# Low halves of the output weights made on GpSimd, spread over pairs of heads

## The edit

The four splits leave VectorE. GpSimd does each of them in two operations: behind its scalings of head 2, 4, 6 or 8 it multiplies the raw chunk by 64 in place, and behind those of head 3, 5, 7 or 9 it subtracts the high half from it and writes the low half. GpSimd's loop over the heads of this phase is unrolled for the first 12, as those of the other engines are.

```diff
+                def split_beside(h):
+                    c = 8 + h // 2
+                    if h in (2, 4, 6, 8):
+                        pool.wait_ge(s["w_hi"], c + 1)
+                        pool.tensor_scalar(raw(c), raw(c), SW, 1.0, ALU.mult, ALU.mult).then_inc(s["w_scaled"], 1)
+                    elif h in (3, 5, 7, 9):
+                        pool.wait_ge(s["w_scaled"], c - 8)
+                        pool.tensor_tensor(split_dst(c, LO), raw(c), split_dst(c, HI), ALU.subtract).then_inc(s["w_lo"], 1)
+
+                if b == 0:
+                    some_first(pool, scaled, 1, split_beside)
+                else:
+                    heads(pool, scaled)
...
                     if at(h, *norm):
                         ln_norm(ph + 1, (2 * norm.index(h), 2 * norm.index(h) + 1), False)
-                    if ph == 1 and at(h, 3, 5, 7, 9):
-                        split_lo(9 + (h - 3) // 2)
```

More of the change, by code:

```diff
@@ L187, in attention_block @@
             qi_mm qi_hi qi_lo logit_mm relu_ok acc_ok q_mm q_hi q_lo score_mm sm_ok exp_ok rec_ok
-            ph_hi ph_lo pt_in recs_ok pv_mm o_hi o_lo wo_mm wo_t x2_ok ga_in dchain mask_ok pscale seen pseen spseen zero_ok zero_st""".split()
+            ph_hi ph_lo pt_in recs_ok pv_mm o_hi o_lo wo_mm wo_t x2_ok ga_in dchain mask_ok w_scaled pscale seen pseen spseen zero_ok zero_st""".split()
         s = {n: sem("a_" + n) for n in names}
@@ L475, in scaled @@
                         pool.tensor_scalar(erecs[:, t:t + 1], erec[:, t:t + 1], SP_, 1.0, ALU.mult, ALU.mult).then_inc(s["recs_ok"], 1)
-                heads(pool, scaled)
+                def split_beside(h):
[10 more added lines that the diff above has]
+                    heads(pool, scaled)
         @block.scalar
```

## The program it belongs to

```python
scores = jnp.einsum('bthd,btkd->bhtk', q, k_sel) * hd ** (-0.5)
p = jax.nn.softmax(scores, axis=-1)
o = jnp.einsum('bhtk,btkd->bthd', p, v_sel)
return o.reshape(B, S, H * hd) @ wo        # H = 16, hd = 128, wo: 2048 x 512
```

## The kernel as it stood

| | |
|---|---|
| time, median of 3 runs | 1828.57 us (1826.61 to 1832.46) |
| the profiled execution: its time, its span | 1828.09 us, 1826.3 us |
| PE busy | 1770.0 us (97%) |
| VectorE (DVE) busy | 1381.5 us (76%) |
| ScalarE (ACT) busy | 993.9 us (54%) |
| GpSimd (POOL) busy | 366.5 us (20%) |
| split of one `wo` chunk, VectorE, L733, x4 | 2.28 us each, starts 184.2 to 251.1 us |

### Profiler output for the unedited kernel

How to read it: one execution, slowest core, us unless ns; L and a number is a source line. 1 busy time by engine, 2 the same in 40 slices (tenths; PEclk the granted TensorE clock), 3 DMA queues, 4 the chain that set the end, 5 groups by cost and what they waited for, 6 DMA issues and landing times. The chain is left out here.

```text
span 1826.3 us, 40055 instructions
## 1 busy us (share of the span) xinstructions
PE 1770.0 (97%) x13200; PEld 1087.4 (60%) x13200; DVE 1381.5 (76%) x2986; ACT 993.9 (54%) x2012; POOL 366.5 (20%) x610
## 2 busy tenths in 40 slices
PE   7997999999999999999999999999999999999998
PEld 3444555555565555646645444888888887884443
DVE  5788887868778787788857454777777777777986
ACT  5545766246671576618844334666666666663332
POOL 0000000000000000001100771332323233224660
PEclk9998999999999999999999999999999999999999
DMA  9941433133331333326628885788888888867983
GB/s 366 396 155 29 105 59 70 46 81 71 60 57 50 85 59 69 72 75 116 110 82 191 299 279 180 267 295 300 292 293 287 301 291 294 297 214 258 306 273 129
DMA packets 277259, 331.34 MB, mean 181 GB/s; under 512 B 194216, under 2 KB 195752, under 8 KB 270000
## 3 DMA queue, kind: packets, MB, share of 16 engines
q1 hardware_dynamic: 253104, 189.66, 36.8%
q0 software_dynamic: 24064, 140.52, 21.6%
HBM read 216.87 MB, written 67.13 MB: 155 GB/s over the span
## 5 line engine op out<-in xcount | busy, mean ns | idle before, releaser
L475 POOL TENSOR_SCALAR erec<-erec 128x1 f32<-128x1 f32 x256 | 48.7, 190 | 857.3 <-DVE erec L922 855.9
L1866 DVE SCALAR_TENSOR_TENSOR wp<-raw,wp 128x2816 f16<-128x2816 f32 (+1 forms) x90 | 199.7, 2219 | 19.8 <-ACT wp L1669 19.8
L645 ACT ACTIVATE probs<-probs,nmx 128x512 f32<-128x512 f32 (+3 forms) x256 | 141.0, 551 | 81.2 <-DVE nmx L938 81.2
L2136 PE MATMUL fb<-tiles,wp 128*128 128x256 f16 (+1 forms) x1728 | 169.6, 255 | 0.0
L1669 ACT ACTIVATE wp<-raw 128x2816 f16<-128x2816 f32 (+1 forms) x90 | 165.5, 1839 | 3.4 <-DMA raw<-in_w13s 3.2
L2152 PE MATMUL fb<-wp,rhp 128*128 128x512 f16 (+3 forms) x864 | 163.9, 343 | 0.0
L2136 PEld LDWEIGHTS fb<-tiles,wp 128*128 128x128 f16 x1728 | 144.7, 98 | 16.0
L1871 DVE SCALAR_TENSOR_TENSOR wp<-raw,wp 128x1536 f16<-128x1536 f32 (+1 forms) x92 | 114.5, 1245 | 48.6 <-ACT wp L1674 48.4
L1726 ACT ACTIVATE rhp<-rhf 128x256 f16<-128x256 f32 (+1 forms) x144 | 54.8, 381 | 174.9 <-DVE rhf L1942 174.9
L857 DVE SCALAR_TENSOR_TENSOR small<-rl,iw,small 128x128 f32<-128x128 f32 x240 | 124.6, 545 | 14.7 <-ACT rl L588 14.7
L1041 PE MATMUL pair<-kiT,qiT 128*128 128x128 f16 (+3 forms) x624 | 108.2, 300 | 19.3 <-DVE qiT L963 9.8
(11 more groups left out here) (318 smaller groups left out, 3580.7 us busy)
## 6 DMA issues: line engine op xcount, KB each, us to landing
raw<-in_w13s SPq DMA_DIRECT2D x42, 512.0 KB, 5.4
sorted_scratch<-zrow SPq DMA_DIRECT2D x20, 1024.0 KB, 13.3
tiles<-sorted_scratch SPq DMA_DIRECT2D x32, 512.0 KB, 4.8
expert_scratch<-later SPq DMA_DIRECT2D x32, 512.0 KB, 3.7
raw<-in_w2s SPq DMA_DIRECT2D x44, 256.0 KB, 3.3
xt<-in_x SPq DMA_DIRECT2D x20, 256.0 KB, 4.1
oT<-in_wqi SPq DMA_DIRECT2D x4, 1024.0 KB, 7.8
wo<-in_wmod SPq DMA_DIRECT2D x4, 1024.0 KB, 10.6
```

What stands on the lines that cost most here:

```text
L645: act.activation(probs[:, span(t)], probs[:, span(t)], ACT.Exp, scale=-1.0, bias=nmx[:, t:t + 1], accum_out=esum[:, t:t + 1]).then_inc(s[" ...
L1866: dve.scalar_tensor_tensor(out=wp13[:, slot, LO, 0:width], in0=raw13[:, slot, 0:width], scalar=SW, in1=wp13[:, slot, HI, 0:width], op0=ALU ...
L2136: ins = pe.matmul(HB[u][ct][0:m, g, 0:w], wp13[:, u, a, a0:a0 + m], xT[:, u, c * KT + k, 0:w], start=(n == 0), stop=(n == 11))
```

## A guess before measuring

The prediction took a tight ring of PE, ScalarE and VectorE to set the pace, with VectorE deciding: 11.8 us lost waiting for GpSimd, less 3.8 gained, net +8. It predicted 1837 us, range 1826 to 1843.

## On the chip

The edit cost 0.83% of the run time.

| | before | after |
|---|---|---|
| time, median | 1828.08 us (1826.61 to 1832.46, 6 runs) | 1843.88 us (1841.84 to 1844.84, 6 runs) |
| ratio to before, 95% interval | | 1.0083 (1.0072 to 1.0093), which is 13 to 17 us |
| profiled execution: time, span | 1828.09 us, 1826.3 us | 1843.69 us, 1841.8 us |
| VectorE busy | 1381.5 us | 1388.5 us |
| GpSimd busy | 366.5 us | 393.3 us |

VectorE lost four splits of 2.28 us and yet has 7.0 us more busy time: some operation of it became longer.

The account below looks back on a forecast made before the run.

Parts of the forecast that it names:

- The direction and the mechanism: VectorE's four low-half operations on the probabilities wait for GpSimd's operation to end; slower by over 0.3%, chance 0.58.
- The gain of the removal: Four 2.28 us splits leave VectorE; odd heads fall from 11.52 to 10.56 us at best, at most 3.8 us.
- The scalings cost nothing: In heads 3, 5, 7, 9 GpSimd's one-input pass makes VectorE lose 1.2 us each, which those heads have room for.
- The subtraction was priced: GpSimd's subtraction estimated at 3.5 us as two passes; VectorE loses about 2.95 us in heads 4, 6, 8, 10.
- the sum: Over the heads: 4 x 2.95 = 11.8 us lost to VectorE's wait, less 3.8 gained, net +8.
- The other way: VectorE and GpSimd read side by side: 3.8 us won, about 1.5 given back in head 10, 1826.3 us; within 0.3% 0.38.

## Looking back

### Why the prediction was right in direction and too small

**The direction and the mechanism held.** The prediction said that GpSimd's operations would not make its own scalings late, but would hold up VectorE's four low-half operations on the probabilities, whose operands both lie in SBUF, until they ended. The main cause of the slowdown is just this. The kernel turns in a ring of bodies, one for each head, and four of them, 4, 6, 8 and 10, hold a subtraction on GpSimd (the forecast calls them heads 4, 6, 8 and 10). In each of these the first of the four operations took 4.04 to 4.06 us instead of 0.75 and ended half a microsecond behind the subtraction. With fills in the place of the same GpSimd operations, 3.55 us long, which write SBUF and read nothing, all four together took their old 1.94 us. With the subtraction started later in the body, another operation with two SBUF operands, the first addition to the index scores, took 3.78 us instead of 0.34 in bodies 4, 6 and 8. Operations with one operand in PSUM kept their old 0.69 us: in bodies 5 and 7 one began in the midst of GpSimd's scaling; those that overlapped a subtraction had begun up to 0.17 us before it. The Trainium skill, "SBUF — State Buffer", section "Who interferes with whom", states that a VectorE instruction with two SBUF inputs contends with a GpSimd instruction that reads SBUF and not with one that only writes; these runs agree on both halves, with 4.04 against 0.75 us and with 1.94 us beside the fills.

**The gain of the removal was sized a little low.** The prediction allowed 3.8 us at most for taking four splits of 2.28 us off VectorE, all of it in the four bodies that held a split. With the splits gone and nothing in their place, those four took 3.75 us less, and the four between and behind them another 0.74 us that the prediction left out. Bodies 3 to 12 together took 4.45 us less and the kernel 1824.82 us, 0.9982 of before (0.9973 to 0.9992).

**The scalings cost nothing, as said.** The prediction put a hold-up of 1.2 us into each of bodies 3, 5, 7 and 9, where GpSimd multiplies a chunk by 64, and said that they had room for it. In bodies 3 and 9 the scaling held the four operations up by 1.1 us (3.03 instead of 1.94), in bodies that had just lost a 2.28 us split; in bodies 5 and 7 VectorE came to them when the scaling was over or nearly so (1.94 and 2.01 us). The bodies with a scaling ran in 10.4 to 10.5 us wherever the clock was whole.

**The subtraction was priced a little low.** The prediction estimated 3.5 us, two passes at the rate of a fill; the trace has 4.08. The first operation behind it took 3.28 us longer, where the prediction had 2.95 us a body. Bodies 6 and 8 hid some 0.6 us of that, though the prediction gave them no room: with TensorE kept busy through the wait they took 2.7 us more than with nothing in the place of the splits. So this moved the sum little. The Trainium skill, "GPSIMD Engine Reference", section "Elementwise — side-by-side cycle accounting", gives 4497 ns for an fp32 `tensor_tensor` add of 2048 elements. Here a subtraction with one fp16 operand and an fp16 result took 4.08 us; the fp32 form did not run.

**The step that failed is the sum: it held VectorE's wait, 11.8 us, less the gain, and nothing for what the wait does to TensorE.** While VectorE was held up, TensorE stood idle for 3.10, 2.44, 2.41 and 2.85 us in bodies 4, 6, 8 and 10, where before the change it had not waited longer than 0.81 us in these bodies. Its granted clock fell to 0.88 to 0.97 of full in bodies 4 to 6 and to 0.92 and 0.96 in bodies 10 and 11, where it had been 1.00 before the change; behind the wait of body 8 it stayed at 1.00. In body 5 twelve matmuls of 512 columns took 3.97 us instead of 2.75. With 20 matmuls whose result nobody reads set into each wait, and all else as in the change, the clock stayed at 1.00 and bodies 3 to 12 came out 7.8 us above the kernel before. Without them these bodies are 12.0 us above. So the clock's part is 4.25 us in these bodies, a little over half of the forecast net loss of 8. With the added matmuls the kernel took 1.0035 of before (1.0021 to 1.0049), 6 us more.

That 7.8 us lie so close to the forecast +8 is in part luck, as three wrong sizes cancel. With the clock held, the four bodies with a subtraction took 12.0 us more than with nothing in the place of the splits (forecast 11.8): the subtraction was longer than estimated, and two of the bodies hid some of it. The four bodies with a scaling took 0.2 us more, where the forecast had nothing. The gain was 4.45 us instead of 3.8.

In all the measured ratio of 1.0083 is 15 us; the 3 us that remain lie outside bodies 3 to 12, in stretches whose code the change does not touch and whose clock dips in some of the profiled executions and not in others. They were not traced to a cause; with them the time, 1843.88 us, came out 0.9 us above the upper end of the forecast range.

**The other way, in which the two engines would read side by side, did not happen**; its second half, about 1.5 us given back where ScalarE waits for the last subtraction, did. ScalarE waited 2.4 us in body 10 for it, since the attention output lies over the staging slots (4.08 us of subtraction, beside 1.9 of ScalarE's own high halves; the prediction took 3.5 and VectorE's 1.94). In the change this ran beside VectorE's own hold-up; with the fills, where nothing else held the head up, ScalarE's wait was 1.9 us, and body 10 took 14.55 us, with the clock at 0.89, beside 11.22 with nothing in the place of the splits.

### What to carry to other kernels

Work moved from VectorE to an idle GpSimd isn't free when it reads SBUF: VectorE's next operation with two SBUF operands waits for its end, and the trace books that as a longer operation, not as idle time, so look at the durations by shape. Before moving such work, list which VectorE operations will fall under it, and put it beside those that take one of their two operands from PSUM, or keep it short. And when TensorE paces a ring, price a new wait twice: once as the wait (here 7.8 us, net of the gain), and once as the slower matmuls that can come after it (4.25 us).

### What the runs showed of the hardware that was not expected

- Twenty matmuls whose result nobody reads, set into each of four waits of TensorE of 2.4 to 3.1 us, took 4.25 us off bodies 3 to 12: the granted clock stayed at 1.00, where it had fallen to 0.88 in body 6.
- GpSimd fills 128x2048 in 1.81 us, whether fp32 or fp16, scales it in place in 1.90 (fp32) and subtracts fp16 from fp32 in 4.08.
- A VectorE operation of 128x128 that met the subtraction 0.4 us after its start took 3.78 us instead of 0.34, and one of 128x512 that met it 0.6 us after its start took 4.04 instead of 0.75: here the length of the hold-up went by what was left of GpSimd's operation, not by the size of VectorE's.
